# The graph by source with 440 slots instead of 448, its last chunk of 8 slots

**Profiler page.** How to read it: one execution, slowest core, us unless ns; L and a number is a source line. 1 busy time by engine, 2 the same in 40 slices (tenths; PEclk the granted TensorE clock), 3 DMA queues, 4 the chain that set the end, 5 groups by cost and what they waited for, 6 DMA issues and landing times. The chain is left out here.

```text
span 4604.9 us, 74020 instructions
## 1 busy us (share of the span) xinstructions
PE 3271.1 (71%) x14810; PEld 2321.7 (50%) x14898; DVE 3259.3 (71%) x11036; ACT 2262.7 (49%) x8991; POOL 2863.4 (62%) x2739
## 2 busy tenths in 40 slices
PE   2787886877817777745777774677773668888886
PEld 1566664655615555533555543445442356666664
DVE  9877775866636666665777775778776378877786
ACT  0555554666513334344666663333343446655565
POOL 0577776777757777705777751777771076666632
PEclk9855555577656666666667776666665778888889
DMA  1000000000034444414555542444442386666642
GB/s 50 2 2 2 2 2 13 13 12 13 12 86 127 127 128 131 123 21 137 148 140 141 139 104 68 128 126 128 129 127 21 112 235 196 198 195 195 194 112 65
DMA packets 237503, 449.18 MB, mean 98 GB/s; under 512 B 82142, under 2 KB 134012, under 8 KB 236732
## 3 DMA queue, kind: packets, MB, share of 16 engines
q0 software_dynamic: 130816, 317.16, 26.5%
q1 hardware_dynamic: 106374, 128.47, 8.8%
HBM read 415.61 MB, written 29.80 MB: 97 GB/s over the span
## 5 line engine op out<-in xcount | busy, mean ns | idle before, releaser
L1555 POOL DMA_INDIRECT rows.4<-feats,by_dst_other.1 x464 | 510.2, 1100 | 457.3 <-issue 236.3
L1555 POOL DMA_INDIRECT rows.2<-feats,by_dst_other.1 x464 | 492.4, 1061 | 272.9 <-issue 137.5
L1555 POOL DMA_INDIRECT rows.3<-feats,by_src_other.1 x448 | 479.5, 1070 | 256.7 <-issue 131.0
L1555 POOL DMA_INDIRECT rows.1<-feats,by_dst_other.1 x464 | 499.2, 1076 | 177.9 <-issue 134.7
L964 POOL DMA_INDIRECT by_dst_records<-r_rec.1,r_idx.1 x448 | 443.5, 990 | 161.0 <-issue 127.4
L964 POOL DMA_INDIRECT by_src_records<-r_rec.2,r_idx.2 x416 | 412.4, 991 | 143.6 <-issue 104.2
L1775 ACT ACTIVATE rows.4<-rows.4,xres.1 128x65 f32<-128x65 f32 x1856 | 448.0, 335 | 0.9
L1686 PE MATMUL m_p.4<-rows.4,xres.1 128*128 128x264 f32 x1044 | 338.6, 455 | 101.7 <-DVE rows.4 L1924 67.1
L1667 PE MATMUL m_p.3<-rows.3,m_oh.3 128*128 128x260 f32 x896 | 386.9, 581 | 25.0 <-DVE rows.3 L1924 24.6
L1775 ACT ACTIVATE rows.2<-rows.2,e_prob.2 128x33 f32<-128x33 f32 x1856 | 397.9, 314 | 0.0
L1686 PE MATMUL m_p.1<-rows.1,m_oh.1 128*128 128x260 f32 x522 | 272.3, 627 | 30.4 <-issue 16.5
(11 more groups left out here) (748 smaller groups left out, 8608.3 us busy)
## 6 DMA issues: line engine op xcount, KB each, us to landing
e_line.1<-by_dst_own_row SPq DMA_DIRECT2D x29, 512.0 KB, 4.2
e_line.2<-by_dst_own_row SPq DMA_DIRECT2D x29, 512.0 KB, 4.3
e_line.4<-by_dst_own_row SPq DMA_DIRECT2D x58, 256.0 KB, 4.7
e_line.3<-by_src_own_row SPq DMA_DIRECT2D x28, 512.0 KB, 4.1
xres.1<-by_dst_masks SPq DMA_DIRECT2D x232, 48.0 KB
e_mask.2<-by_dst_masks SPq DMA_DIRECT2D x29, 320.0 KB
rows.1<-feats,by_dst_other.1 POOLq DMA_INDIRECT x464
rows.2<-feats,by_dst_other.1 POOLq DMA_INDIRECT x464
```

The costliest lines, as they stand in the source:

```text
L1555: pool.indirect_dma_start(out=rows[:, s % RING, :], out_offset=None, in_=feats, in_offset=bass.IndirectOffsetOnAxis(ap=g.other[:, s:s + 1] ...
```

**Timings so far.**

- median of 3 runs: 4607.7 us (4603.85 to 4608.23)
- profiled execution: span 4604.9 us, 74020 instructions
- busy share of the span: PE 71%, DVE 71%, POOL 62%, PEld 50%, ACT 49%
- gathers by source, L1555 rows.3: x448, 479.5 us busy, 1070 ns each
- additions by source, L1934 acc.3: x448, 189.5 us busy, 423 ns each
- sums by source, L1667 m_p.3: x896, 386.9 us busy, 581 ns each

**Task.**

```python
feats = einsum('nf,hfo->hno', x, W)                        # 4 heads of 64
z = s_self[:, edge_row] + s_neigh[:, edge_col]
e = where(z > 0, z, 0.2 * z) * adj_val[None, :]
alpha = exp(e - m[edge_row]) / segment_sum(...)            # softmax over the edges of one row
out = segment_sum(alpha[:, None] * feats[edge_col], edge_row) + bias
```

**Change tried.** The number of slots of the graph by source is rounded up to a multiple of 8, not of 16; that of the graph by destination stays as it is. The last of the 28 chunks then has 8 slots, and the places that count halves of own scores take a last half that is not full. The core of the diff:

```diff
-        self.slots = -(-((real + self.tiles * (P - 1)) // P) // 16) * 16
+        by = 16 if loops else 8
+        self.slots = -(-((real + self.tiles * (P - 1)) // P) // by) * by
         self.rows = self.slots // 4
...
     def halves(c):
         s0, m = chunks[c]
-        return range(s0 // HALF, (s0 + m) // HALF)
+        return range(s0 // HALF, -(-(s0 + m) // HALF))
...
-                size = HALF * P
-                sp.dma_start(line[:, hh % 2, :], g.own_row[hh * size:(hh + 1) * size].rearrange("(a f) -> a f", a=1)
+                first_slot, count = hh * HALF, min(HALF, SLOTS - hh * HALF)
+                size = count * P
+                sp.dma_start(line[:, hh % 2, 0:size], g.own_row[first_slot * P:first_slot * P + size].rearrange("(a f) -> a f", a=1)
...
-                    if i == HALF - 1:
+                    if i == HALF - 1 or s == SLOTS - 1:
                         ins.then_inc(S["own_picked"].sem, 1)
...
-                    elif c + 2 < NCH and i in (1, 2):
+                    elif c + 2 < NCH and i in (1, 2) and 8 * (i - 1) < chunks[c + 2][1]:
                         pick_own(c + 2, 8, 8 * (i - 1))
...
-                    dve.tensor_scalar(hot[:, hh % 2, :], line[:, hh % 2, :], iota_col[:, 0:1], None, ALU.is_equal).then_inc(S["own_hot"].sem, 1)
+                    size = min(HALF, SLOTS - hh * HALF) * P
+                    dve.tensor_scalar(hot[:, hh % 2, 0:size], line[:, hh % 2, 0:size], iota_col[:, 0:1], None, ALU.is_equal).then_inc(S["own_hot"].sem, 1)
```

More of the change, by code:

```diff
@@ L1998, in _ @@
             S["chain"].base += steps[0]
-        counts = dict(parts=5, selectors=3, own_hot=SLOTS // HALF, own_picked=SLOTS // HALF, messages=NG,
+        counts = dict(parts=5, selectors=3, own_hot=-(-SLOTS // HALF), own_picked=-(-SLOTS // HALF), messages=NG,
                       messages_too=SLOTS if NC == 2 else NG * len(BY_ACT), slot_sums=SLOTS,
@@ L2011, in stream_edges @@
         for j in range(2):
-            line_in[j].base += 16 * len(range(j, SLOTS // HALF, 2))
+            line_in[j].base += 16 * len(range(j, -(-SLOTS // HALF), 2))
             mask_in[j].base += LOADS * len(range(j, NCH, 2))
```

**After the run.** About level: a run takes 0.29% less time than it did.

The kernel after takes 4593.48 us (median of 10 runs) against 4606.81 us for the kernel before in the same comparison (10 runs): a ratio of 0.9971, 95% interval 0.9962 to 0.9979, 13.3 us less. The profiled execution's own time is 4593.02 us, its span 4591.2 us, against a span of 4604.9 us before.

A forecast was written before the change was run, and what follows sets the result against it. It took the third layer's stream to end in a chain: last rows landed, chunk 26, then chunk 27 worked off. Wait 6.2 and groups 6.7 us sum to 12.9 less, 0.5 charged; likeliest 4595.5 us, 4589 to 4603 in 8 of 10.

The forecast's parts named there:

- VectorE's wait for the last chunk's rows: Third layer's stream by source: VectorE's 6.20 us idle for a gather in the row of chunk 27's score goes entirely.
- The ceiling: End of the stream by source: half a chunk should land about 13 us earlier, before VectorE is free.
- two of the last chunk's four groups: Chunk 27, rescaling to the layer's finish: 13.4 us shrink by two groups of four, 6.7 us.
- the steps between these two stay: Between chunk 27's score and its rescaling: same number of instructions of nearly the same width, so no gain.
- 110 instead of 112 rows of sorted records: Writing and reading the sorted records: a less even split over transfer engines could cost 1 or 2 us; 0.5 charged.
- The feared doubling of the read and the mask store: Sorted records' read (8.8 us) and mask store both double: some 17 us more, kernel near 4612 us; chance of slower 0.03.
- the sort's pieces over 440 instead of 448 elements: In the sort: pieces over fewer elements give a few tenths of a microsecond.
- the 26.8 us between the last two chunks: Stream's end: chunks 26 and 27 got their rows 26.8 us apart, so half a chunk lands about 13 us earlier.

**Why the prediction was right.**

The change removes 13.3 us (4606.81 to 4593.48 us), because VectorE no longer waits for gathers of empty slots ahead of the last chunk of the stream by source, about 6 us, and has two groups less to work off in it, about 7 us. The runs show each by itself: with only the last eight gathers left out the kernel took 4601.02 us, with only the two groups gone and the gathers kept 4600.55 us, against 4606.85 us for the kernel before.

- The forecast took 6.2 us for VectorE's wait for the last chunk's rows, half of its 12.9 us. That was right: in the kernel after the last chunk's score (the first step that needs its rows) waits for nothing and comes 20.4 instead of 26.8 us after that of the chunk before. The ceiling was read rightly too: it expected half a chunk's rows about 13 us earlier (eight gathers are 11 us of GpSimd's time), but counted only the 6.2 us by which VectorE is free earlier, and the score came 6.4 us sooner after that of the chunk before.
- It took 6.7 us for two of the last chunk's four groups. Measured: from the last rescaling of the accumulator, from which the last chunk's groups are worked off, to the layer's finish 13.4 us became 6.8 us, 6.6 us less.
- It held that the steps between these two stay. They do, to 0.5 us (20.6 to 20.1 us): the steps that form the last chunk's weights run on half the partitions or half the width, and the durations hardly change, as with the scans of 0.40 and 0.41 us on 64 and on 32 partitions.
- It charged 0.5 us for 110 instead of 112 rows of sorted records. The read took 0.7 us longer. (With this charge its terms give 4595.3 us, where it stated 4595.5.) The feared doubling of the read and the mask store, which would have made the kernel slower, did not come: the store's bytes moved at 204 instead of 262 GB/s, but the next stage began no later for it.
- It hoped for a few tenths of a microsecond from the sort's pieces over 440 instead of 448 elements. Behind the read they don't show: 17.2 us from the first use of the records to the next stage, before and after.
- What the forecast did not see is why the wait was that long. It read the 26.8 us between the last two chunks as the pace at which rows land there. The last 20 slots hold no edges and read row 0 throughout; with the empty records naming 128 different rows the kernel before falls to 4600.51 us, its wait to 0.78 us, and the change takes it on to 4592.53 us, 8.0 us more. So about 5 of the 13 us are the price of repeated reads that the change happened to take off the end, and not of slots as such. That the wait ends with the spread rows is shown; the size of the 5 us rests on the traces (13.5 us against 8.4 us from the score of the chunk before the last to the finish), as the times scatter too widely to give it. The forecast needed only the length of the wait, which it read from the trace.

The profiled executions also differ outside this stream: it began 3.7 us earlier after (2850.62 against 2854.27 us), and what follows its finish took 2.9 us longer (1094.6 against 1091.7 us). Two other kernels with 448 slots began it at 2850.3 us and two with 440 slots at 2852.7 and 2853.7 us, so this looks like scatter between executions and no part of the gain.

**What to carry to other kernels.**

In a stream whose gathers run one chunk ahead of the work, the end is a chain of its own: the last rows landed, the chunk before worked off, the last chunk worked off. Price slots taken from the end by the wait and the groups in that chain, not by the stream's mean per slot, and cap what earlier rows can bring by the moment at which the consumer is free. Before padding is cut, look at what it reads: padding that points at one row can be slower to fetch than real data.

**What the hardware showed that was not expected.**

Gathers whose 128 entries all name one row of the table in device memory are slow: 0.52 us of an engine's time a packet against 0.16 us with 128 different rows, the 16 transfer engines 0.92 busy with this queue at 81 GB/s (1.62 MB in 20 us) against 0.36 busy at 101 GB/s (2.01 MB in 20 us), in the last part of the stream where all the slots being gathered are empty. GpSimd issued both at nearly the same pace, the last twenty 1.36 and 1.33 us apart, so hardly anything shows on its own rows; it shows as a queue that falls behind and as a wait on the engine that uses the rows. Why the same row costs more was not tried.
